# A cross-attention and FFN kernel: projections moved one pipeline step earlier, first pass reordered, second batch's queries projected in the prologue

## The chip, the cores and the metric

The kernel runs on one core of a Trainium2 chip. TensorE multiplies matrices, VectorE and ScalarE read TensorE's results in PSUM, GpSimd works on SBUF alone, and SP issues most DMAs. The metric is the device time of one execution in microseconds; of several runs the median is taken.

## The reference

Eight batches of 256 rows of 256 numbers go through a block of cross attention with 16 heads of 16, and then through a coupled FFN; both are added to the input with a gate.

```
x = x + tanh(g_xattn) * xattn(layernorm(x), ctx, ctx, Wq.., Wk.., Wv.., Wo..)
    q, k, v = proj(layernorm(x)), proj(ctx), proj(ctx)
    softmax(q @ k.T / sqrt(16)) @ v, heads joined, @ Wo.T + bo
x = x + tanh(g_ffn) * ffn(layernorm(x))
    three cycles: tf = coupling_net(out)   # 256 -> 256 -> 128 -> 64 -> 1, gelu
                  out = out + (0.1 + r * (0.7 gf + 0.3 tf - 0.5) * 2) * twist(out)
```

The softmax's maxima are computed, not assumed, and float32 accuracy is kept by splitting operands into a high and a low part.

## The kernel before

A batch passes five stages, A to E, and a step of the main loop (`run_steps`, steps 1 to 9) works on up to five batches at once. `Step.batch` (L82) gives a stage's batch: step minus the stage's place in "ABCDE", so in step s stage A has batch s, B batch s-1, C batch s-2, D and E the next. The first batches' A is done in a prologue.

- **A** transposes the context (`transpose_context`) and the normalised input (`transpose_x`), and projects queries and keys (`project_q`, `project_k`). ScalarE writes the high parts (`q_hi`, `k_hi`), VectorE the low parts (`low_q`, `low_k`, `split_context`), and SP copies both into stacked operands `q_st`, `k_st` (`stack_queries`, `stack_keys`: twelve DMAs a batch). A ring of three holds the stacks; GpSimd fills each of them once (`fill_second`, `fill_third`) before its first use.
- **B** computes scores for the row maxima (`max_product`, L652); VectorE reduces them (`max_of`, L1326), two per score group. The maxima are split (`split_max`: a conversion, L1337, and a difference, L1339), transposed, copied and stored as further rows of `q_st` by SP (`store_max`).
- **C** computes the scores again, less the maxima (`exp_product`, L660), ScalarE takes the exponential, and `times_value_pair` (L719) multiplies by values, 16 matmuls a pair.
- **D** transposes and normalises the outputs (`norm_outputs`), projects them (`project_y`), and forms the new state and its statistics; **E** transposes the state for the FFN (`transpose_state`).

In each step TensorE runs eight score groups, j = 0 to 7, and each group is followed by other pieces in a fixed order written out in `step`. Every engine has such a list with its own waits, and SP a list of DMAs, which start in order. TensorE may overwrite a bank of maxima scores only when VectorE has reduced the pair of the group before (`max_bank_free`). Transposes and projections share three PSUM banks; `USES` (L256) lists what uses which, in order, and `free_bank` waits for the use before.

GpSimd scales the input of every batch but the first (`normalize_input`), from statistics that VectorE made a step earlier (`input_statistics`). It also forms the low parts of batch 1 (`low_second`). In steps 8 and 9 the first FFN products (`products`) stand between the score groups, and the FFN follows as a tail.

## Time and profile before

| | us |
|---|---|
| median of three runs (266.24 to 268.43) | 267.01 |
| the profiled execution's own time | 267.34 |
| its span, first to last instruction | 265.5 |
| TensorE busy (91%) | 241.5 |
| VectorE busy (74%) | 195.3 |
| ScalarE busy (64%) | 168.7 |
| GpSimd busy (47%) | 125.2 |

The chain of work that ended last lies to 77% on TensorE and to 11% on VectorE. By the timeline the prologue lasts until 15.84 us, step 1 until 28.22, step 2 until 50.42, steps 3 to 9 until 194.17, and the FFN tail to the end. A busy TensorE is not one at its peak, since its matmuls overlap.

### The profile page before, as it was taken

To read this page: it belongs to the slowest core of one execution; us is meant where nothing else is said; L and a number is where in the kernel's file an instruction comes from. 1 tells how busy PE (TensorE), PEld (TensorE's weight loads), DVE (VectorE), ACT (ScalarE), POOL (GpSimd) and SP (SyncE) were. 2 spreads that over 40 slices of the span, in tenths; PEclk is the share of its full clock that TensorE was granted. 3 is DMA by queue.
4 is the path that set the end of the run, shared out by engine and by line. 5 is a ranking of instruction groups with operands and counts; after the bars stand their busy time and mean duration, and the time that the engine had idled before them with its cause. 6 is when DMAs were issued, how large, how long until landed. Compare 5 with 4: busy or idle time off the path is not lost.

```text
span 265.5 us, 5723 instructions
## 1 busy us (share of the span) xinstructions
PE 241.5 (91%) x1970; PEld 171.1 (64%) x1970; DVE 195.3 (74%) x478; ACT 168.7 (64%) x362; POOL 125.2 (47%) x166
## 2 busy tenths in 40 slices
PE   7787598999899999999899989999999898999970
PEld 6665365777678777677678657756675666565640
DVE  5589969689889889889869886641411429998885
ACT  2453458567667767767667767587676555656765
POOL 5497959213344253353330240095093599992002
PEclk9999779999999999999999999999999999999996
DMA  5853534524224224205204200000000000000045
GB/s 159 284 192 127 195 102 159 175 85 159 83 86 163 80 84 155 88 7 175 67 7 159 84 2 5 0 6 0 2 0 0 0 2 1 1 0 4 0 139 178
DMA packets 24727, 21.37 MB, mean 80 GB/s; under 512 B 3851, under 2 KB 24667, under 8 KB 24699
## 3 DMA queue, kind: packets, MB, share of 16 engines
q1 hardware_dynamic: 23162, 19.95, 22.5%
q10 hardware_dynamic: 1008, 0.92, 1.0%
q0 software_dynamic: 528, 0.14, 0.4%
q8 instruction: 16, 0.26, 0.4%
q14 instruction: 13, 0.10, 0.1%
HBM read 5.97 MB, written 2.10 MB: 30 GB/s over the span
## 4 chain that ended last, share of the span: by engine, by line
PE 77%; DVE 11%; ACT 4%; issue 3%; DMA 1%; ACTq 1%; POOL 1%; DVEq 1%; POOLq 0%
PE bank L617 18%; PE bank L719 11%; PE bank L652 10%; PE bank L767 9%; PE bank L796 8%; PE bank L611 6%; DVE neg_max L1326 5%; PE bank L660 5%; PE bank L787 4%; PE bank L805 3%; PE bank L745 2%; DMA x<-in_L_xattn_Wq_dram 1%; DVE max_parts L1337 1%; DVE x L1510 1%; PE bank L817 1%
## 5 line engine op out<-in xcount | busy, mean ns | idle before, releaser
L1326 DVE TENSOR_REDUCE neg_max<-bank 128x2 f32<-128x512 f32 x128 | 81.8, 683 | 13.5 <-PE bank L652 13.2
L1132 ACT ACTIVATE probs<-bank 128x512 f32<-128x512 f32 x128 | 69.8, 599 | 22.0 <-PE bank L660 21.5
L652 PE MATMUL bank<-k_st,q_st 63*128 63x256 f32 x256 | 47.6, 315 | 4.8 <-DVE neg_max L1326 2.4
L660 PE MATMUL bank<-q_st,k_st 64*128 64x256 f32 x256 | 47.5, 316 | 0.0
L652 PEld LDWEIGHTS bank<-k_st,q_st 63*128 63x128 f32 x256 | 34.1, 189 | 18.4 <-issue 10.7
L490 POOL TENSOR_TENSOR var_eps<-mean_var_all,eps 128x2 f32<-128x2 f32 x8 | 1.6, 202 | 82.6 <-DVE mean_var_all L1367 82.6
L660 PEld LDWEIGHTS bank<-q_st,k_st 64*128 64x128 f32 x256 | 33.6, 189 | 2.3 <-issue 2.0
L719 PE MATMUL bank<-probs,v_sl 128*32 128x256 f32 x512 | 34.6, 388 | 0.0
L796 PE MATMUL bank<-v_sl,w_sb 128*128 128x512 f32 x48 | 23.6, 614 | 0.5 <-ACT v_sl L1038 0.5
L536 POOL TENSOR_SCALAR xr<-x,mean_var_all,rstd_all 128x256 f32<-128x256 f32 x16 | 22.3, 1401 | 0.0
L719 PEld LDWEIGHTS bank<-probs,v_sl 128*32 128x32 f32 x512 | 13.4, 110 | 10.4 <-ACT probs L1132 0.6
L1030 ACT ACTIVATE q_hi<-bank,bqk 128x256 fp32r<-128x256 f32 x16 | 6.8, 471 | 18.1 <-PE bank L617 16.6
L505 POOL TENSOR_SCALAR xn<-x_in,mean_var,rstd 128x256 f32<-128x256 f32 x14 | 17.0, 1222 | 0.7
L527 POOL TENSOR_SCALAR x2n<-x,mean_var_all,rstd_all 128x256 f32<-128x256 f32 x14 | 17.0, 1223 | 0.7
L541 POOL TENSOR_SCALAR tw<-xr 128x128 f32<-128x128 f32 x32 | 16.9, 551 | 0.7
L617 PE MATMUL bank<-x_t,wq_t 128*128 128x256 f32 x64 | 16.1, 392 | 0.9 <-ACT x_t L1073 0.9
L1038 ACT ACTIVATE v_sl<-bank,b_sb 128x512 f32<-128x512 f32 x24 | 15.2, 687 | 1.7 <-PE bank L787 1.7
L1045 ACT ACTIVATE probs<-bank,b_sb 128x512 f32<-128x512 f32 x12 | 8.2, 687 | 12.5 <-PE bank L796 12.5
L617 PEld LDWEIGHTS bank<-x_t,wq_t 128*128 128x128 f32 x64 | 11.4, 189 | 4.9 <-issue 2.5
L796 PEld LDWEIGHTS bank<-v_sl,w_sb 128*128 128x128 f32 x48 | 8.1, 189 | 9.9 <-issue 6.5
L515 POOL TENSOR_TENSOR x_b<-x_in,bo_bc 128x256 f32<-128x256 f32 x16 | 11.8, 759 | 4.9 <-DVE bo_bc L1289 4.9
L1379 DVE RECIPROCAL rden<-bank 128x16 f32<-128x16 f32 x16 | 4.0, 252 | 11.8 <-PE bank L745 11.8
(205 smaller groups left out, 522.8 us busy)
## 6 DMA issues: line engine op xcount, KB each, us to landing
q_st<-q_hi SPq DMA_DIRECT2D x32, 128.0 KB, 2.1
k_st<-k_hi SPq DMA_DIRECT2D x30, 128.0 KB, 2.1
x_in<-in_x_dram SPq DMA_DIRECT2D x8, 256.0 KB, 2.7
c_in<-in_ctx_dram SPq DMA_DIRECT2D x8, 256.0 KB, 3.2
q_st<-q_lo SPq DMA_DIRECT2D x16, 128.0 KB, 2.1
k_st<-k_lo SPq DMA_DIRECT2D x16, 128.0 KB, 2.1
out_dram<-x SPq DMA_DIRECT2D x4, 256.0 KB, 2.2
out_dram<-x SPq DMA_DIRECT2D x7, 128.0 KB, 1.8
```

The lines of the kernel that those rows point to most:

```text
L505: last = nc.gpsimd.tensor_scalar(xn[:, t, :], x_in[:, a.n(), t, :], mean_var[:, t, 0:1], rstd[:, t:t + 1], ALU.subtract, ALU.mult)
L527: last = nc.gpsimd.tensor_scalar(x2n[:, t, :], x2[:, d.n(), t, :], mean_all[:, d.n(), t:t + 1], rstd_all[:, d.n(), t:t + 1], ALU.subtract, ...
L536: last = nc.gpsimd.tensor_scalar(xr[:, b, t, :], x2[:, b, t, :], mean_all[:, b, t:t + 1], rstd_all[:, b, t:t + 1], ALU.subtract, ALU.mult)
L541: last = nc.gpsimd.tensor_scalar(tw[:, b, :, to * Q:(to + 1) * Q], xr[:, b, :, of * Q:(of + 1) * Q], factor, None, ALU.mult)
L617: last = nc.tensor.matmul(psum, lhs_t, rhs, start=(i == 0), stop=(i == len(pairs) - 1))
L652: return nc.tensor.matmul(psum[:, t * S:(t + 1) * S], q_st[b.ring][rows, j, t * P:(t + 1) * P], k_st[b.ring][rows, j, :], start=True, stop ...
L660: return nc.tensor.matmul(st_bank[e][:, i * S:(i + 1) * S], k_st[c.ring][rows, 2 * g + i, t * P:(t + 1) * P], q_st[c.ring][rows, 2 * g + i ...
L719: last = nc.tensor.matmul(pv_bank[SLOT * i:SLOT * (i + 1), g % 2 * S:(g % 2 + 1) * S], v_sl[:, c.u, t, 4 * g + i, :], probs[:, j % 4, 2 * ...
L767: last = nc.tensor.matmul(uv_psum(n)[:, :], x_part[p % 2][ci][:, k // TC, k % TC * P:(k % TC + 1) * P], w_part[:, ci, :], start=(i == 0), ...
L796: last = nc.tensor.matmul(l2_bank[:, :], w2_sb[:, ci, :], h1[n % 2][:, ci, :], start=(ci == 0), stop=(ci == C - 1))
L1132: nc.scalar.activation(probs[:, j % 4, 2 * e_row:2 * e_row + 2, :].rearrange("p i s -> p (i s)"), st_bank[e_row][:, :], ACT.Exp, scale=DK ...
L1326: nc.vector.tensor_reduce(neg_max[:, j // 4, i, j % 4, :], max_psum(b, j, i)[:, :].rearrange("p (t s) -> p t s", t=TC), AX.X, ALU.max, neg ...
```

## The change

Stage A gets its own lag, -1: step s now projects batch s+1, and batch s's copies (SP) are made in step s from projections of step s-1. Step 7 has no batch left for A, and step 1 gets batch 2. The uses of the PSUM banks are dealt out anew, with new waits where a first use differs. In the prologue the queries of batch 1 are projected too, after VectorE and no longer GpSimd scaled its input. Step 1 has its own list of pieces. Value projections move from the eighth score group to the second, and FFN products of step 8 to groups 2, 3, 4 and 7. GpSimd's fills of the second and third stack are cut into eight pieces each and put elsewhere. `layer3` takes over a wait of `layer4`.

The core of the diff, with lists of the same kind on ScalarE and the smaller waits left out (in a `step`, TensorE's pieces follow the scores of group j, VectorE's its maxima):

```diff
+LAG = {"A": -1, "B": 1, "C": 2, "D": 3, "E": 4}
...
-        lag = STAGES.index(stage)
+        lag = LAG[stage]
...
-            [("c_t", "A", ct_lo_done, 1, 1), ("k", "A", k_lo_done, 2, 2), ("v", "B", v_done, 1, 1)],
-            [("max1", "C", max_t_copied, 2, 2), ("x_t", "A", x_t_copied, 1, 1), ("q", "A", q_lo_done, 2, 2),
-             ("max0", "B", max_t_copied, 2, 1), ("x2_t", "E", state_ready, 2, 2)],
+            [("max1", "C", max_t_copied, 2, 2), ("v", "B", v_done, 1, 1), ("c_t", "A", ct_lo_done, 1, 1),
+             ("k", "A", k_lo_done, 2, 2), ("x2_t", "E", state_ready, 2, 2)],
+            [("x_t", "A", x_t_copied, 1, 1), ("max0", "B", max_t_copied, 2, 1), ("q", "A", q_lo_done, 2, 2)],
...
+                if at is not None and at.base == 0 and name in "qk":
+                    pe.wait_ge(signal, 1)
+                    break
...
+        FIRST_PRODUCTS = (2, 3, 4, 7)
...
@@ SP @@
             def step(st):
...
-                    stack_queries(a, range(C))
-                    stack_keys(a, range(C))
+                    stack_keys(n, range(C))
+                    stack_queries(n, range(C))
                 if b and st.base > 1:
                     store_max(b, 0)
...
@@ GpSimd @@
+            def fill_stacks(u):
+
+                for tile, value, done in ((q_st[u], 0.0, q_zeroed[u]), (k_st[u], 1.0, k_ones[u])):
+                    for h in range(HC):
+                        nc.gpsimd.memset(tile[:, h, :].bitcast(FP32), value).then_inc(done, 1)
...
                 if st.base == 1:
+                    input_scale(At(2))
+                    normalize_input(At(2))
                     low_second(0, o_n, q_hi, q_lo, q_lo_done)
                     low_second(1, x_b, k_hi, k_lo, k_lo_done)
-                if st.base + 1 < B:
-                    n = At(st.base + 1)
+                    fill_stacks(2)
+                if st.base + 2 < B:
+                    n = At(st.base + 2)
                     input_scale(n)
                     normalize_input(n)
...
             input_scale(At(0))
+            pool.wait_ge(xn_done, 1)
+            fill_stacks(1)
             input_scale(At(1))
-            normalize_input(At(1))
-            fill_second()
+            fill_values()
             run_steps(step)
...
@@ TensorE @@
             def layer3(n):
                 pe.wait_ge(g2_done, n + 1)
+                if n == 0:
+                    pe.wait_ge(state_ready, 2 * (B - 1))
...
             def step(st):
...
                     if j == 1:
+                        if b and st.base > 1:
+                            project_v(st, b, 0)
+                            project_v(st, b, 1)
                         if d:
                             transpose_outputs(st, d, 1)
+                    if j == 2 and st.base == LAST:
+                        transpose_state(st, e)
+                    if j == 2 and a and st.base > 1:
+                        transpose_context(st, a)
                     if j == 3:
                         if d:
                             transpose_normed(st, d)
+                        if a and st.base > 1:
+                            transpose_x(st, a)
+                    if j == 4:
+                        if b and st.base > 1:
+                            transpose_max(st, b, 0, "max0")
+                        if a and st.base > 1:
                             project_k(st, a)
...
+                    if j == 7 and a and st.base > 1:
+                        project_q(st, a)
+                    if st.base == 1:
+                        if j == 0:
+                            transpose_weight(3, weight_bank[3])
+                        if j == 1:
+                            project_k(Step(0), At(1))
+                        if j == 3:
+                            transpose_x(st, a)
+                        if j == 4:
+                            project_v(st, b, 0)
+                            project_v(st, b, 1)
+                            transpose_max(st, b, 0, "max0")
+                        if j == 5:
+                            transpose_context(st, a)
+                        if j == 6:
+                            project_q(st, a)
+                        if j == 7:
+                            project_k(st, a)
+                    if st.base == B and j in FIRST_PRODUCTS:
+                        products(0, FIRST_PRODUCTS.index(j))
...
-            transpose_context(Step(1), At(1))
-            transpose_x(Step(1), At(1))
-            transpose_weight(3, weight_bank[3])
+            transpose_context(Step(0), At(1))
+            transpose_x(Step(0), At(1))
+            project_q(Step(0), At(1))
...
@@ VectorE @@
             def step(st):
...
+                    if st.base == 1:
+                        if j == 0:
+                            split_context(At(1))
+                        if j == 5:
+                            input_statistics(At(3))
+                        if j == 6:
+                            split_context(a)
+                    if st.base == 2 and j == 0:
+                        dve.wait_ge(k_lo_done, 4)
+                        low_k(At(2))
...
+                    if j == 1 and 1 < st.base < B:
+                        if st.base == 2:
+                            dve.wait_ge(q_lo_done, 4)
+                        low_q(At(st.base))
                     if j == 2:
                         if d:
                             norm_outputs(d, 1)
-                        if 1 < st.base and st.base + 1 < B:
-                            input_statistics(At(st.base + 1))
-                    if j == 3 and a:
-                        low_q(a)
...
+                        if 1 < st.base and st.base + 2 < B:
+                            input_statistics(At(st.base + 2))
+                    if j == 3 and a and st.base > 1:
+                        split_context(a)
...
+                    if j == 5 and a and st.base > 1:
+                        low_k(a)
...
-            for o in range(C):
-                low_q(At(0), (o,))
-                low_k(At(0), (o,))
+            low_q(At(0), (0,))
+            low_k(At(0), (0,))
+            normalize_input(At(1))
+            low_q(At(0), (1,))
+            low_k(At(0), (1,))
             weight_lo(2)
-            split_context(At(1))
+            input_statistics(At(2))
```

TensorE at the end of the prologue and the beginning of step 1, before and then changed. `ident,x` is a weight's transpose, `x_t,wq_t` the query projection, `ct_hi,wkv_hi` the start of the key projection, `k_st_52,q_st_49` scores (four matmuls a group here).

```order
L603 MATMUL bank<-ident,x 128x128 x4
L611 MATMUL bank<-ident,c_in 128x128 x4
L611 MATMUL bank<-ident,xn 128x128 x4
L603 MATMUL bank<-ident,x 128x128 x4
L652 MATMUL bank<-k_st_52,q_st_49 128x256 x8
L617 MATMUL bank<-x_t,wq_t 128x256 x4
L652 MATMUL bank<-k_st_52,q_st_49 128x256 x8
L617 MATMUL bank<-ct_hi,wkv_hi 128x256 x2
```

```order
L621 MATMUL bank<-ident,x 128x128 x4
L629 MATMUL bank<-ident,c_in 128x128 x4
L629 MATMUL bank<-ident,xn 128x128 x4
L635 MATMUL bank<-x_t,wq_t 128x256 x4
L670 MATMUL bank<-k_st_52,q_st_49 128x256 x4
L621 MATMUL bank<-ident,x 128x128 x4
L670 MATMUL bank<-k_st_52,q_st_49 128x256 x4
L635 MATMUL bank<-ct_hi,wkv_hi 128x256 x2
```

The query projection of batch 1 now stands ahead of the first scores, and its key projection ahead of the third and fourth score groups.

VectorE in step 4, from the second to the fifth pair of maxima (`neg_max`), before and then changed. `rden` and `o_n` are the normalised outputs, `stats` and `mean_var` the input's statistics.

```order
L1264 TENSOR_TENSOR ct_lo<-bank,ct_hi 128x512
L1326 TENSOR_REDUCE neg_max<-bank 128x2 x2
L1379 RECIPROCAL rden<-bank 128x16
L1383 TENSOR_TENSOR o_n<-bank,rden 128x2x128
L1345 BN_STATS stats<-x_in 128x6 x2
L1350 BN_AGGR mean_var<-stats 128x2 x2
L1326 TENSOR_REDUCE neg_max<-bank 128x2 x2
L1372 SCALAR_TENSOR_TENSOR q_lo<-bank,bqk,q_hi 128x256 x2
L1337 CAST max_parts<-neg_max 128x16
L1339 TENSOR_TENSOR max_parts<-neg_max,max_parts 128x16
```

```order
L1411 SCALAR_TENSOR_TENSOR q_lo<-bank,bqk,q_hi 128x256 x2
L1363 TENSOR_REDUCE neg_max<-bank 128x2 x2
L1418 RECIPROCAL rden<-bank 128x16
L1422 TENSOR_TENSOR o_n<-bank,rden 128x2x128
L1384 BN_STATS stats<-x_in 128x6 x2
L1389 BN_AGGR mean_var<-stats 128x2 x2
L1363 TENSOR_REDUCE neg_max<-bank 128x2 x2
L1301 TENSOR_TENSOR ct_lo<-bank,ct_hi 128x512
L1374 CAST max_parts<-neg_max 128x16
L1376 TENSOR_TENSOR max_parts<-neg_max,max_parts 128x16
```

The query split and the context split changed places; outputs and statistics stay between the third and fourth pair.

SP in step 4, before and then changed: one batch's loads, copies and stores of maxima.

```order
L320 DMA x_in<-in_x_dram 128x2x256
L324 DMA c_in<-in_ctx_dram 128x2x256
L340 DMA q_st_50<-zeros 2x8x256
L329 DMA q_st_50<-q_hi 32x4x256 x4
L329 DMA q_st_50<-q_lo 32x4x256 x2
L329 DMA k_st_53<-k_hi 32x4x256 x4
L329 DMA k_st_53<-k_lo 32x4x256 x2
L366 DMA q_st_49<-max_t 2x8x128 x4
```

```order
L332 DMA x_in<-in_x_dram 128x2x256
L336 DMA c_in<-in_ctx_dram 128x2x256
L341 DMA k_st_53<-k_hi 32x4x256 x4
L341 DMA k_st_53<-k_lo 32x4x256 x2
L352 DMA q_st_50<-zeros 2x8x256
L341 DMA q_st_50<-q_hi 32x4x256 x4
L341 DMA q_st_50<-q_lo 32x4x256 x2
L378 DMA q_st_49<-max_t 2x8x128 x4
```

The same DMAs stand there, keys first; what they wait for is now made a step earlier.

## Rows read from the trace of the kernel before

**Rows 1.** Busy time by step, steps 1 to 8: stretch, its length, engines, PEclk.

```profile
core 0: us, PE busy (x) PEld busy (x) DVE busy (x) ACT busy (x) POOL busy (x), PEclk, DMA share, GB/s
15.84:28.22 12.38, 9.09 (x66) 6.94 (x66) 11.96 (x24) 4.68 (x12) 10.38 (x14) 1.00 0.41 141
28.22:50.42 22.20, 19.63 (x163) 13.71 (x164) 17.10 (x34) 12.90 (x27) 15.08 (x24) 0.85 0.48 149
50.42:70.67 20.25, 19.25 (x197) 14.36 (x196) 18.89 (x47) 13.58 (x28) 4.89 (x7) 1.00 0.40 133
70.67:90.24 19.57, 19.57 (x198) 14.61 (x198) 17.41 (x42) 13.61 (x31) 7.97 (x10) 1.00 0.33 111
90.24:110.28 20.04, 19.68 (x200) 14.66 (x199) 17.82 (x43) 14.63 (x35) 8.05 (x10) 1.00 0.33 109
110.28:130.68 20.40, 19.62 (x198) 14.62 (x199) 18.10 (x45) 14.55 (x33) 8.21 (x11) 1.00 0.24 82
130.68:150.28 19.60, 19.60 (x200) 14.64 (x200) 15.78 (x33) 13.64 (x31) 4.56 (x6) 1.00 0.25 84
150.28:172.45 22.17, 21.47 (x196) 14.85 (x195) 15.86 (x33) 14.83 (x33) 4.72 (x6) 1.00 0.01 3
```

**Rows 2.** Timeline at the end of step 6, SP and TensorE: start, length, engine, work.

```profile
125.81 2.41 SPq L329 DMA_DIRECT2D k_st<-k_lo  x2
128.26 1.13 SPq L366 DMA_DIRECT2D q_st<-max_t  x2
...
130.68 0.35 PE L652 MATMUL bank<-k_st,q_st 63*128 63x256 f32 x1 [0.78 <-issue]
```

**Rows 3.** Chain of waits, steps 3 and 5: start, length, what.

```profile
69.67 1.00 issue
...
95.52 1.00 PE bank L719 x16
96.52 1.92 PE bank L617 x8
99.13 0.59 PE bank L611 x4
...
103.70 1.61 PE bank L617 x12
```

**Rows 4.** Timeline of VectorE in step 6, third to fifth maxima.

```profile
115.50 1.28 DVE L1326 TENSOR_REDUCE neg_max<-bank 128x2 f32<-128x512 f32 x2
116.70 0.25 DVE L1379 RECIPROCAL rden<-bank 128x16 f32<-128x16 f32 x1
...
118.14 0.25 DVE L1350 BATCH_NORM_AGGREGATE mean_var<-stats 128x2 f32<-128x6 f32 x2
118.94 1.29 DVE L1326 TENSOR_REDUCE neg_max<-bank 128x2 f32<-128x512 f32 x2 [0.55 <-PE bank L652]
...
122.83 0.68 DVE L1264 TENSOR_TENSOR ot_lo<-bank,ot_hi 128x512 fp32r<-128x512 f32 x1
```

**Rows 5.** Timeline of all engines where the prologue ends.

```profile
14.31 0.63 PE L611 MATMUL bank<-ident,c_in 128*128 128x128 f32 x4 [1.58 <-DVE k_lo L1372]
...
15.46 0.59 ACT L1073 COPY x_t<-bank 128x512 f32<-128x512 f32 x1
...
15.84 0.74 PE L652 MATMUL bank<-k_st,q_st 63*128 63x256 f32 x8
...
16.38 3.88 DVE L1326 TENSOR_REDUCE neg_max<-bank 128x2 f32<-128x512 f32 x6
```

**Rows 6.** The same timeline, GpSimd and VectorE in step 1 and after it.

```profile
22.46 1.43 POOL L457 TENSOR_TENSOR k_lo<-x_b,k_hi 128x256 fp32r<-128x256 f32 x2 [1.21 <-ACT x_b L1089]
...
27.33 1.81 POOL L460 MEMSET q_st<- 128x2048 f32 x1
...
28.11 2.80 DVE L1337 CAST max_parts<-neg_max 128x16 fp32r<-128x16 f32 x1
...
29.08 1.80 POOL L461 MEMSET k_st<- 128x2048 f32 x1
```

**Rows 7.** DMA issues of the page: what, times, size, us to landing.

```profile
x_in<-in_x_dram SPq DMA_DIRECT2D x8, 256.0 KB, 2.7
```

More of the change, by code:

```diff
@@ L274, in free_bank @@
                 at = Step(st.base + (i - back) // len(order)).batch(stage)
+                if at is not None and at.base == 0 and name == "max1":
+                    continue
+                if at is not None and at.base == 0 and name in "qk":
+                    pe.wait_ge(signal, 1)
+                    break
+                if at is not None and at.base == 1 and name in "qk":
+                    pe.wait_ge(full_done["qk".index(name)], C)
+                    break
                 if at is not None:
@@ L280, in max_bank @@
         def max_bank(at, use):
+            if use == "max1" and at.base == 0:
+                return pv_bank
             return misc[1] if use == "max0" and at.base == B - 1 else misc[bank_of(use)]
@@ L394, in step @@
             def step(st):
-                a, b, c = st.batch("A"), st.batch("B"), st.batch("C")
-                a = a if st.base >= 2 else None
+                b, c = st.batch("B"), st.batch("C")
+                n = At(st.base) if 2 <= st.base < B else None
                 if c:
@@ L399, in step @@
                 if st.base == 1:
+                    load(At(3))
                     stack_queries(At(1), (0,))
@@ L715, in times_values @@
                     pe.wait_ge(v_done, c.count(1, 1))
+                if j == 0 and c.base == 0:
+                    pe.wait_ge(max_t_copied, 2)
                 if j % 4 == 0 and (c.base > 0 or j):
@@ L931, in _ @@
             transpose_weight(1, weight_bank[1])
-            transpose_context(Step(0), At(0))
-            transpose_x(Step(0), At(0))
+            transpose_context(Step(-1), At(0))
+            transpose_x(Step(-1), At(0))
             pe.wait_ge(wq_copied, 1)
@@ L1161, in step @@
                             copy_outputs(c, 0)
-                        if b:
+                        if b and st.base > 1:
                             copy_max(b, 0, "max0")
-                    if j == 6 and st.base == 1:
-                        copy_values(b)
+                        if a and st.base > 1:
+                            split_k(a)
                     if j == 7:
@@ L1168, in step @@
                             copy_state(e, misc[bank_of("x2_t")])
-                        if b and st.base > 1:
-                            copy_values(b)
+                        if a and st.base > 1:
+                            split_q(a)
+                    if st.base == 1:
+                        if j == 0:
+                            copy_weight(3, weight_bank[3])
+                        if j == 1:
+                            split_k(At(1))
+                            copy_full(1, x_b, misc[bank_of("k")])
+                        if j == 3:
+                            copy_x_t(a)
+                        if j == 4:
+                            copy_values(b)
+                            copy_max(b, 0, "max0")
+                        if j == 5:
+                            copy_context(a)
+                        if j == 6:
+                            split_q(a)
+                        if j == 7:
+                            split_k(a)
                     if st.base == B:
```

119 lines of the change are left out of this document (38 added, 81 removed).

## The prediction

> **What bounds the kernel now.** I read the table by steps first, then the chain of waits, then the timelines at three places. In the table the reader is to see that TensorE fills steps 4 and 7 to the last hundredth (19.57 of 19.57 us, 19.60 of 19.60) and steps 3, 5 and 6 but for 0.4 to 1.0 us, while VectorE has 15.8 to 18.9 us of work in the same steps [rows 1]. So steady steps are bound by TensorE, with VectorE close behind. Step 1 is the reverse: VectorE is busy 11.96 of 12.38 us, TensorE 9.09. Step 2 is 22.20 us at a mean granted clock of 0.85; between levels of 1.0 and 0.5 (2.4 and 1.2 GHz) that is 30% of the step, 6.7 us, at the lower level, after an end of step 1 and a start of step 2 in which TensorE mostly waited.
>
> At the end of a step the reader is to look at SP's queue. In step 6 the last key copies are issued until 128.22, only then the two rows of maxima until 129.39, and TensorE starts step 7 at 130.68 after 0.78 us idle [rows 2]. The chain has the same wait of 1.00 us at 69.67, the end of step 3 [rows 3].
>
> **The change, part by part.**
>
> *Step ends.* With a batch's projections made a step before their copies, SP's twelve copies (keys first now, then queries, behind the same two loads) wait for nothing late in the step, and the maxima are stored long before the next step asks. Against the floor of 19.57 us, steps 3, 5 and 6 are 0.7, 0.5 and 0.8 us longer [rows 1], and step 3 lacks 0.3 us or more of work, so its wait of 1.0 counts. Gain 1.0 + 0.5 + 0.8 = **-2.3 us**. What is late next is VectorE.
>
> *VectorE inside steps 3 to 5.* Statistics of the input stay behind the third pair of maxima, but the query projection (1.92 us [rows 3]) no longer stands there on TensorE; two sets of transposes do, which take 0.6 us each, or 0.5 where the next work overlaps the end [rows 3]. From the third to the fifth score group TensorE then needs two score groups of 0.7 [rows 5], one value product of 1.00 and three transposes: 3.9 to 4.2 us. VectorE needs, from the third group on, 0.54 us until its maximum can start [rows 5], 1.20 for the pair, 1.69 for the normalised outputs and the statistics [rows 4], and 0.66 for the first maximum of the fourth group: 4.1 us for the first bank and 4.7 for the second, which TensorE wants 0.25 us after the first. Stall 0.25 to 0.55 us; I take 0.55, since a transpose's end is hidden by whatever follows it. In the trace of before VectorE stood idle 0.55 us at this place [rows 4]: the slack is gone. Three steps have statistics here (the load stands in the queue behind the stored maxima, some 3.8 us into the step, and lands 2.7 us later [rows 7], about 1 us before it is wanted: nothing). Steps 3 and 4 also begin with VectorE 1 us late from the gate and bias work at the ends of steps 2 and 3, which fell into slack; 0.9 us for both, between 0 and 1.5. Sum 3 x 0.55 + 0.9 = **+2.6 us**.
>
> *Prologue, steps 1 and 2.* Transposes of the second batch no longer wait 1.58 us for the last `k_lo` [rows 5]; its input, scaled by VectorE, is there by then (rstd comes about 11.6; two scalings, 0.74 us at the first batch, plus at most one GpSimd fill). So the copy of `x_t` moves from 15.46 to 14.5 and ends at 15.1. But the query projection now stands ahead of the first scores: 15.1 + 1.92 = 17.1 instead of 15.84. VectorE starts at 17.6 and has in step 1 sixteen maxima (9.6 us at 1.20 a pair), two context splits (0.6 each, as the split at 122.83 [rows 4]), statistics (1.1) and a split of maxima (0.4), and stands idle 1.0 us because the third scores come behind the key projection, which itself needs the split context: it ends near 31.0. TensorE's last key projection waits for the second context split at 29.9 and ends at **31.6**, where step 2 starts, against 28.22. Step 2 then has 16.8 us of TensorE work at full clock (before: the same kinds of work) and waits of 1.05 us at its start (keys of the third batch are split there before the values may be projected), 0.45 at the fifth scores, 0.9 and 0.35 at the seventh and eighth, where no output projection covers the maxima: 19.55 us, to 51.15. Before: 50.42. **+0.7 us**, with one more batch projected.
>
> In this walk the split of the first half's maxima meets GpSimd's sixteen fills. GpSimd's last `k_lo` difference ended at 22.46 + 1.43 = 23.89 in the trace of before [rows 6] and hangs on the key projection, which stays where it was (19.5 to 21.1); the fills now follow at once, and the conversion is due at 24.05. A fill of an eighth costs at least 1.80/8 = 0.23 us, sixteen 3.6 to 4.5. Before, the conversion at 28.11 took 2.80 us: it was held through the rest of one fill and all of the next, to 30.88, and got in although a third followed [rows 6]. Below: 0.2 us, one piece. Above: 4 us, all sixteen. I take 0.4, two pieces, as that row waited over one boundary and got in at the second; inside step 1 the other terms absorb it. The Trainium skill (SBUF — State Buffer, "SBUF: two separate sides") states that the pair of ports shared by VectorE and GpSimd is locked for a whole instruction and that whoever starts first has it. By that rule the conversion would get in after one piece, and the sum would not change by more than 0.2 us; the row speaks against it, since a second fill went ahead of a conversion that had waited 0.97 us.
>
> *Step 7* has no batch to project: two transposes, 1.92 and 1.61 us [rows 3], 4.7 us in all, leave 14.9 of 19.60. VectorE's 15.78 us of busy time lose a context split and a key split (1.4). With both near 15 us, hand-offs at the fourth and eighth maxima and the residual cost about 1.2: 16.1. **-3.5 us**, between -4.7 and -2.5.
>
> *Steps 8 and 9.* Values are projected before the first FFN product, which thus no longer waits for its split input: of 1.1 us of waits in step 8's 22.17 [rows 1] I keep 0.75, as VectorE enters late: **-0.35**. In step 9 the transposes of the state (0.59 us, price of [rows 3]) filled a wait for the second FFN input; now they stand behind it: **+0.55**. The remaining bank swaps, the moved wait of `layer3` and the filler order of step 8 have work or long-finished signals in front of them: nothing.
>
> **Sum**: -2.3 + 2.6 + 0.7 - 3.5 - 0.35 + 0.55 = -2.3 us. The profiled execution took 267.34 us, so 265.0; the median of the runs is 0.33 below that execution, so **264.7 us**. About 1% (2.7 us) is what a measurement tells from no change here.
>
> **Rivals.**
> (1) *The fills hold the conversion to their end* (slower). One mechanism in step 1, deciding if the conversion is not let in for more than about 2 us: 3.6 us more, and with TensorE idle that long the clock falls as before; 6.7 us at half level with TensorE waiting for a third of it cost 2.2. 264.7 + 5.8 = 270.5 us. For: the 2.80 us row. Against: it did get in between two fills.
> (2) *VectorE keeps up*: if the transposes take their longer time and the late starts are absorbed, 2.1 us of the 2.6 go: 262.6 us. For: VectorE was never what TensorE waited for in steps 4 to 7. Against: 0.55 us of idle time against a cover of 1.92 us taken away.
> (3) *The clock falls anyway*: my walk leaves TensorE waits of 1.2 us each in step 1; 264.7 + 2.2 = 266.9 us.
> (4) *The change doesn't do what it says*: step ends stay, because the stores of maxima land late anyway, 264.7 + 2.3 = 267.0 us.
>
> **How the numbers follow.** Chances: forecast 0.38, (1) 0.18, (2) 0.24, (3) 0.12, (4) 0.08. The forecast's own spread, from the bounds on step 7 and on the late starts, is 263.5 to 266.0. The range 261.8 to 268.5 holds all but (1) and the tail of (2). Faster by over 1% (under 264.3) is nearly all of (2) and 0.14 of the forecast: 0.37. Slower by over 1% (over 269.7) is (1): 0.18. Within 1%: 0.45.
>
> **What would show it.** Right: steps 4 to 6 end with no wait before the next scores, VectorE has no idle time before the fourth maxima and TensorE a gap of some 0.6 us before the fifth scores in steps 3 to 5; step 7 takes about 16 us; step 2 starts near 31.6 at a clock of 1.0. The first conversion of maxima shows which of 0.4 and 4 us it waits. Wrong: step 2 starting before 30 or after 33, step 7 over 17.5, or a VectorE that waits for the input's load.

## The result, and the profile after

The changed kernel takes 271.65 us (median of six runs, 269.96 to 273.06), beside 266.62 us for the kernel before on the same chip: a ratio of 1.018, with a 95% interval of 1.014 to 1.021. It is slower by 1.8%, outside the range of the prediction (261.8 to 268.5), and near the 270.5 of rival (1). The profiled execution took 271.64 us, with a span of 269.8.

First the table by steps, as [rows 1] (stretch, its length, busy time of each engine with its count, PEclk, DMA share, GB/s), of the changed kernel:

```profile
17.05:35.75 18.70, 13.92 (x91) 10.73 (x91) 16.09 (x25) 6.35 (x15) 12.86 (x28) 0.91 0.40 131
35.75:58.52 22.77, 19.15 (x163) 13.96 (x162) 14.97 (x35) 13.36 (x29) 12.09 (x20) 0.93 0.42 128
58.52:78.56 20.04, 19.66 (x195) 14.22 (x194) 18.08 (x41) 13.05 (x26) 4.75 (x6) 1.00 0.33 108
78.56:98.53 19.97, 19.72 (x201) 14.54 (x200) 17.96 (x47) 14.28 (x32) 8.11 (x10) 1.00 0.34 110
98.53:118.48 19.95, 19.73 (x200) 14.53 (x199) 17.52 (x41) 14.28 (x32) 8.06 (x10) 1.00 0.33 109
118.48:137.98 19.50, 19.50 (x199) 14.45 (x198) 16.79 (x38) 14.14 (x32) 4.72 (x6) 1.00 0.25 85
137.98:154.56 16.58, 15.40 (x171) 10.86 (x171) 14.09 (x32) 11.77 (x24) 4.72 (x6) 1.00 0.30 100
154.56:176.35 21.79, 21.37 (x196) 14.92 (x196) 16.02 (x34) 15.09 (x36) 4.72 (x6) 1.00 0.01 2
176.35:198.47 22.12, 20.88 (x162) 13.50 (x161) 6.70 (x18) 16.20 (x36) 11.24 (x15) 1.00 0.01 3
```

The second number of each line, set beside [rows 1], gives the whole account. The prologue is 1.21 us longer (first scores at 17.05 instead of 15.84), step 1 6.32, step 2 0.57. Steps 3 to 6 together are 0.80 shorter, step 7 is 3.02 shorter, step 8 0.38 shorter, step 9 0.40 longer (22.12 against the 21.72 from 172.45 to 194.17), and the tail is the same. The sum is +4.30 us, which is the difference of the spans, 269.8 - 265.5. So from step 3 on the change gains 3.8 us, and 8.1 us are lost before step 3, where the prediction had 0.7.

Now step 1, from the timeline of the same kernel (start, length, engine, line, work; in brackets the idle time before and what ended it), to be read beside [rows 6]:

```profile
23.96 2.08 POOL L458 MEMSET q_st<- 128x256 f32 x8
...
24.27 3.82 DVE L1374 CAST max_parts<-neg_max 128x16 fp32r<-128x16 f32 x1
...
25.98 2.08 POOL L458 MEMSET k_st<- 128x256 f32 x8
...
28.40 0.28 PE L756 MATMUL bank<-ident,max_parts 128*32 128x128 f32 x1 [3.08 <-DVE max_parts L1376]
```

The conversion (the first half of the split of the maxima, 16 numbers a row) starts at 24.27 and ends at 28.09, with the last of GpSimd's sixteen fills (28.06). TensorE waits 3.08 us for the split. The prediction had 0.4 us here. In step 2 the same timeline has a second stop:

```profile
43.70 0.75 DVE L1384 BATCH_NORM_STATS2 stats<-x_in 128x6 f32<-128x256 f32 x2 [1.84 <-DMA x_in<-in_x_dram]
...
45.68 0.35 PE L670 MATMUL bank<-k_st,q_st 63*128 63x256 f32 x1 [2.06 <-DVE neg_max L1363]
```

VectorE waits 1.84 us for the load of batch 4's input, the maxima behind it in its queue come late, and TensorE waits 2.06 us for a free bank. And twice the granted clock falls, to the lower of its two levels, 1.2 GHz (the same columns as the table by steps):

```profile
30.03:33.45 3.42, 3.42 (x12) 2.52 (x8) 3.35 (x9) 0.29 (x1) 1.41 (x3) 0.50 0.35 120
47.10:50.51 3.41, 3.41 (x21) 2.66 (x13) 0.97 (x2) 0.94 (x3) 3.41 (x6) 0.50 0.49 165
```

Each fall comes after one of the two stops. In the first, the query projection (eight matmuls, 1.92 us at [rows 3]) takes 3.5 us.

### The profile page after: what moved, and what is told of

It reads as the page before. It is cut to its first block, busy times and chain, and to the rows that moved or that the text cites. A ratio compares the mean times of both kernels' runs of the same rounds, so it can differ in the third digit from the quotient of the medians.

```text
span 269.8 us, 5753 instructions
## 1 busy us (share of the span) xinstructions
PE 243.3 (90%) x1970; PEld 172.1 (64%) x1970; DVE 195.6 (73%) x480; ACT 168.8 (63%) x362; POOL 124.0 (46%) x192
## 4 chain that ended last, share of the span: by engine, by line
PE 77%; DVE 10%; ACT 6%; issue 2%; DMA 2%; ACTq 1%; DVEq 0%; SPq 0%; POOL 0%; POOLq 0%
PE bank L635 20%; PE bank L739 10%; PE bank L670 10%; PE bank L789 9%; PE bank L818 8%; PE bank L678 4%; PE bank L809 4%; PE bank L629 4%; DVE neg_max L1363 3%; PE bank L766 2%; PE bank L829 2%; DMA x_in<-in_x_dram 2%; PE bank L957 2%; DVE max_parts L1374 1%; DVE x L1559 1%
## 5 line engine op out<-in xcount | busy, mean ns | idle before, releaser
L670 PE MATMUL bank<-k_st,q_st 63*128 63x256 f32 x256 | 47.0, 309 | 6.0 <-DVE neg_max L1363 4.2
L670 PEld LDWEIGHTS bank<-k_st,q_st 63*128 63x128 f32 x256 | 33.0, 185 | 20.5 <-issue 13.3
L678 PEld LDWEIGHTS bank<-q_st,k_st 64*128 64x128 f32 x256 | 32.7, 185 | 2.5 <-issue 2.4
L635 PE MATMUL bank<-x_t,wq_t 128*128 128x256 f32 x64 | 17.7, 421 | 2.4 <-ACT x_t L1101 2.4
L635 PEld LDWEIGHTS bank<-x_t,wq_t 128*128 128x128 f32 x64 | 12.5, 207 | 5.2 <-ACT x_t L1101 1.7
L519 POOL TENSOR_SCALAR xn<-x_in,mean_var,rstd 128x256 f32<-128x256 f32 x12 | 14.6, 1222 | 0.6
L504 POOL TENSOR_TENSOR var_eps<-mean_var,eps 128x2 f32<-128x2 f32 x8 | 1.6, 195 | 25.7 <-DVE mean_var L1389 25.7
```

Source lines behind the costliest of these rows:

```text
L635: last = nc.tensor.matmul(psum, lhs_t, rhs, start=(i == 0), stop=(i == len(pairs) - 1))
L670: return nc.tensor.matmul(psum[:, t * S:(t + 1) * S], q_st[b.ring][rows, j, t * P:(t + 1) * P], k_st[b.ring][rows, j, :], start=True, stop ...
L678: return nc.tensor.matmul(st_bank[e][:, i * S:(i + 1) * S], k_st[c.ring][rows, 2 * g + i, t * P:(t + 1) * P], q_st[c.ring][rows, 2 * g + i ...
```

## The experiments

Line numbers differ a little between the kernels below, as each edit adds or drops lines. The experiments ran on several chips, on which the medians of the kernel before were 266.5 to 267.3 us. Each ratio is to the kernel before on the same chip; a difference between the times of two kernels can be off by up to about 0.8 us, so the lengths of steps are the firmer comparison.

**1. The fills behind the split.** GpSimd waits for the first split before it starts the sixteen fills.

```diff
+                    pool.wait_ge(max_parts_done, 1)
                     fill_stacks(2)
```

> The changed kernel, with GpSimd's sixteen fills of the third stack put behind a wait for the first split of the maxima, so that VectorE's conversion in step 1 (3.82 us in the changed kernel) runs with no fill beside it. Theory A (the back-to-back fills hold the conversion, TensorE stands 3.08 us and the clock then falls from 30.03 to 33.45): the conversion takes about 0.17 us, TensorE's stop before the transposed maxima shrinks from 3.08 us to under 0.8, step 2's first scores move from 35.75 to between 31 and 32.5 (the lower end if the fall of the clock goes as well), and the time from 271.65 to 266.5 to 268.5 us. The second fall of the clock, at 47.10, stays in some place, since what causes it by this theory (the late load) is untouched. Theory B (step 1 is long because four lists of projections were moved into it, and the conversion's wait only lies beside that): step 2 still starts within 1 us of 35.75 and the time stays within 1 us of 271.65.

Measured: 267.39 us, ratio to the kernel before 0.998 (0.994 to 1.001); 4.3 us less than the changed kernel. The timeline of this run shows the conversion and the first eight fills, released by the split:

```profile
24.75 0.17 DVE L1375 CAST max_parts<-neg_max 128x16 fp32r<-128x16 f32 x1
...
25.24 2.08 POOL L458 MEMSET q_st<- 128x256 f32 x8 [0.74 <-DVE max_parts L1377]
```

The table by steps of the same run, steps 1 and 2:

```profile
17.53:32.16 14.63, 12.13 (x90) 9.55 (x90) 12.71 (x26) 6.24 (x15) 11.93 (x26) 1.00 0.47 156
32.16:54.61 22.45, 18.92 (x163) 13.33 (x162) 14.84 (x35) 13.36 (x29) 13.07 (x23) 0.92 0.46 135
```

The conversion takes 0.17 us, step 1 14.63 us instead of 18.70, and its clock stays at 1.00. Theory A holds, and theory B falls: the four lists of projections did not make step 1 long. Step 2 keeps its stop (1.96 us) and one fall of the clock.

**2. The fills at their place, with pauses.** Each fill waits for the one before.

```diff
                     for h in range(HC):
+                        if u == 2 and h > 0:
+                            pool.wait_ge(done, h)
                         nc.gpsimd.memset(...)
```

> The changed kernel, with the sixteen fills at their place, but each of them waiting for the one before, so that GpSimd stops for a moment between two pieces. Theory A (VectorE's conversion is let in only where GpSimd pauses; a queue of fills without a pause keeps it out until the last): the conversion takes 0.2 to 0.7 us, one or two pieces of 0.26 us, step 2 starts between 31 and 33, and the time is within 1 us of the run in which the fills come after the split, 266.5 to 269. Theory B (the conversion is kept out as long as GpSimd has fills to do, paused or not, because two engines share the memory's width): the conversion takes 3.8 us or more, as the fills now take longer, and the time is 271.5 to 273.

Measured: 266.27 us, ratio 0.997 (0.993 to 1.000). The timeline of this run, eight of the fills and the conversion:

```profile
24.17 2.90 POOL L460 MEMSET q_st<- 128x256 f32 x8
...
24.49 0.40 DVE L1376 CAST max_parts<-neg_max 128x16 fp32r<-128x16 f32 x1
```

The table by steps of the same run, step 2, and the stop of TensorE in it, from the timeline:

```profile
32.02:53.22 21.20, 17.72 (x163) 12.81 (x162) 14.81 (x34) 13.37 (x29) 13.78 (x24) 1.00 0.52 143
```

```profile
41.81 0.35 PE L672 MATMUL bank<-k_st,q_st 63*128 63x256 f32 x1 [1.92 <-DVE neg_max L1365]
```

The same sixteen fills, 39% slower in all (2.90 against 2.08 us for eight), now let the conversion in after 0.23 us of waiting: 0.40 us. That this is the number which the prediction took is chance, as its fills had no pauses. A fill takes 0.31 us in both kernels; in the changed kernel one starts every 0.25 us, before the last has ended, and here every 0.37 us, which leaves a pause of some 0.06 us (worked out from the eight). Theory A holds, and theory B falls: what holds the conversion is not that GpSimd has fills to do, but that they follow without a pause. The time is 0.2 us under theory A's range: step 2 has a stop of 1.92 us, as in the run before, yet in this profile the clock does not fall. Step 2 is 1.25 us shorter than there, which prices one fall.

**3. The loads of x a step earlier.** The load of batch 4 is issued at the end of step 1 (34.63) instead of in step 2 (38.97). The fills stay.

```diff
...
                     stack_keys(At(1), (1,))
+                    load_x(At(4))
                 if n:
                     if n.base + 2 < B:
-                        load(At(n.base + 2))
+                        load_c(At(n.base + 2))
...
+                if n and n.base + 3 < B:
+                    load_x(At(n.base + 3))
```

> The changed kernel, with the loads of x (not those of the context) issued one step earlier: that of batch 4 at the end of step 1 instead of in step 2 behind the stores of maxima. The fills stay as they are. Theory C (VectorE's in-order wait for this load, 1.84 us at 43.70, stops TensorE for 2.06 us and the clock falls at 47.10 in consequence): both stops go, step 2 shrinks from 22.77 us to between 19.8 and 21 us (the lower end if the clock stays up), and the time falls by 1.8 to 3.3 us to 268.3 to 269.9 us. Theory D (the load is only the last of several things that are late there, first of all the copies of batch 2's keys and queries, and the clock falls anyway after step 1): step 2 stays within 0.7 us of 22.77, the time within 1 us of 271.65.

Measured: 268.63 us, ratio 1.007 (1.003 to 1.010), 3.0 us less than the changed kernel. Steps 1 and 2 in the table by steps of this run:

```profile
17.53:36.24 18.71, 13.94 (x92) 10.57 (x91) 16.09 (x25) 6.36 (x15) 12.87 (x28) 0.91 0.41 132
36.24:55.68 19.44, 17.72 (x164) 12.80 (x163) 14.98 (x35) 13.28 (x29) 12.13 (x20) 1.00 0.54 159
```

Step 1 keeps its 18.7 us and its fall, step 2 loses both stop and fall: 19.44 instead of 22.77 us, a little under theory C's range. Theory C holds, and theory D falls.

**4. Both mends.** Edits 1 and 3 together.

> The changed kernel with both mends: the fills of the third stack behind the first split of the maxima, and the loads of x one step earlier. Apart they gave 267.39 (that is 4.3 below 271.65) and 268.63 us (3.0 below), and each profile still had one fall of the clock. Theory G (two separate stops, each with its own loss): the losses add, 264.0 to 264.8 us; step 2 starts at 31.9 to 32.4, step 3 at 51.2 to 52, and the clock falls nowhere before the end. Theory H (the stops stand in for one another, as a batch that comes later into step 2 finds its load landed): the second mend gives under 1 us beside the first, 266.4 to 267.4 us. The forecast of the change without its miss was a start of step 3 at 51.15 and a time of 264.7.

Measured: 264.18 us, ratio 0.989 (0.986 to 0.992). Steps 1 and 2 in the table by steps of this run:

```profile
17.14:31.77 14.63, 12.13 (x90) 9.55 (x90) 12.71 (x26) 6.25 (x15) 11.93 (x26) 1.00 0.46 155
31.77:51.20 19.43, 17.72 (x164) 12.80 (x164) 14.88 (x35) 13.29 (x29) 13.12 (x23) 1.00 0.59 170
```

Theory G holds: the losses add. Experiment 1 took 4.07 us from step 1 and experiment 3 took 3.33 us from step 2, and here both steps have the shorter lengths, at a clock of 1.00. Without the two stops step 2 starts at 31.77 and step 3 at 51.20; the prediction had 31.6 and 51.15.

**5. The kernel before without its collision.** Its two large fills held a conversion too [rows 6]; here they wait for that split.

```diff
+                    pool.wait_ge(max_parts_done, 2)
                     fill_third()
...
```

> The kernel before, with its two whole fills of the third stack put behind a wait for the second split of the maxima, the conversion that took 2.80 us beside them (28.11). Theory A: the conversion takes about 0.2 us, step 3's first scores move from 50.42 to between 46 and 48, and the time from 266.6 to 262.5 to 264.5 us; the comparison of the two versions without the collision then says what the rest of the change is worth. Theory B (the conversion's wait lies beside the copies of batch 1's stacks, which step 2 waits for anyway): under 1 us, 265.6 to 267.

Measured: 264.99 us, ratio 0.989 (0.985 to 0.993). The time lies between the ranges of both theories. The conversion takes 0.17 us, but step 3 starts at 49.36 instead of 50.42, later than the 46 to 48 that theory A expected. The clock still falls, as a stretch of the table by steps of this run shows:

```profile
29.89:36.72 6.83, 6.83 (x39) 4.36 (x38) 4.30 (x10) 3.21 (x7) 6.42 (x12) 0.50 0.60 180
```

TensorE had stood 1.73 us from 21.45 and 1.47 us from 26.64. So the comparison that the edit was made for ends even: without stops of its own (experiment 4) the change gives 0.989 of the kernel before, and the kernel before without the collision 0.989 as well, each with an interval of some 0.4% to either side.

**6. The statistics two groups later.** Edit 1, and VectorE's input statistics moved from the third to the fifth score group.

```diff
                     if j == 2:
                         if d:
                             norm_outputs(d, 1)
-                        if 1 < st.base and st.base + 2 < B:
-                            input_statistics(At(st.base + 2))
...
                     if j == 4 and d:
                         split_normed(d)
+                    if j == 4 and 1 < st.base and st.base + 2 < B:
+                        input_statistics(At(st.base + 2))
```

> The changed kernel with the fills of the third stack behind the first split, and VectorE's statistics of the next input two score groups later in steps 2 to 5 (behind the split of the normed outputs instead of behind the second normalising of the outputs); the loads stay where they are. Theory I (steps 3 to 5 are 0.45 us longer than step 6 because the statistics stand in the way of the maxima of the third and fourth group; VectorE has 0.95 us idle two groups later): steps 3 to 5 take 19.5 to 19.7 us instead of 19.95 to 20.05, which is 0.9 to 1.4 us together, and as the load is asked for 3 us later, step 2 loses its wait of 1.8 us as well: 263.0 to 264.8 us. Theory J (TensorE itself is the limit of these steps, busy 19.7 of 20.0 us): steps 3 to 5 stay within 0.1 us, and only the load's wait goes: 264.5 to 265.7 us.

Measured: 263.78 us, ratio 0.987 (0.984 to 0.990). Steps 2 to 5 of this run:

```profile
32.43:51.90 19.47, 17.75 (x164) 12.82 (x163) 14.86 (x35) 13.28 (x29) 12.06 (x22) 1.00 0.51 156
51.90:71.66 19.76, 19.49 (x196) 14.15 (x195) 18.40 (x41) 12.97 (x26) 6.01 (x9) 1.00 0.34 110
71.66:91.16 19.50, 19.50 (x199) 14.47 (x199) 18.13 (x46) 14.14 (x32) 8.29 (x10) 1.00 0.35 112
91.16:110.67 19.51, 19.51 (x201) 14.45 (x200) 17.66 (x41) 14.16 (x32) 8.33 (x10) 1.00 0.34 111
```

Theory I holds: steps 4 and 5 reach the 19.50 us that step 6 has in the changed kernel (step 3 stays 0.06 us above the expected range). TensorE's busy time of 19.7 us shrinks with them, so part of the wait had been counted as busy. The statistics' stall is 0.28 + 0.47 + 0.44 = 1.19 us in three steps. Step 2 (19.47 us) loses its wait for the load too, since it is asked for later.

**7. All three edits.**

> The changed kernel with all three edits: fills behind the first split, loads of x one step earlier, statistics two score groups later. Theory I: within 0.5 us of the run without the earlier loads, 262.8 to 264.6 us, as the statistics ask for the load only after it has landed in both; about 1 us below the run with the two mends alone. Theory J: within 0.4 us of the run with the two mends alone. This is the version that should beat the kernel before (266.6 to 267.0) by over 1% and the kernel before with its own collision mended (264.99) by a little.

Measured: 262.99 us, ratio 0.985 (0.983 to 0.988), 1.2 us below experiment 4, as theory I has it, and 0.8 us below experiment 6, where it had at most 0.5.

**8. Which form is held.** The fills untouched; the first half of the split as a reduction over one element instead of a copy.

```diff
-                nc.vector.tensor_copy(hi, nm)
+                nc.vector.tensor_reduce(hi, nm.unsqueeze(3), AX.X, ALU.max)
```

> The changed kernel with its fills untouched, but the first half of the split written as a reduction over one element (one operand from the on-chip memory) instead of a conversion copy; the second half stays a subtraction of two operands from that memory. Theory K (what the fills keep out are the forms that take the shared path to the memory, the copy and the subtraction of two operands, as the normalising with 1.27 instead of 0.74 us and the subtraction of 0.54 instead of 0.17 us suggest): the reduction takes 0.2 us, the subtraction behind it is held until the last fill at 28.06, and the time stays within 1 us of 271.65. Theory L (the fills keep out every read of that memory by VectorE): the reduction itself is held 3.8 us. Theory M (only the copy is kept out): neither is held, and the time is that of the run with the fills moved, 267.4.

Measured: 266.75 us in one run. The timeline of this run, the fills and both halves of the split:

```profile
24.30 2.08 POOL L458 MEMSET q_st<- 128x256 f32 x8
...
24.62 0.17 DVE L1374 TENSOR_REDUCE max_parts<-neg_max 128x16 fp32r<-128x16 f32 x1
24.87 0.17 DVE L1376 TENSOR_TENSOR max_parts<-neg_max,max_parts 128x16 fp32r<-128x16 f32 x1
...
26.33 2.08 POOL L458 MEMSET k_st<- 128x256 f32 x8
```

Both halves of the split run beside the fills at full speed: theory M, not K, on which I had leaned. The fills kept out the copy, but neither a reduction nor a subtraction with two operands from SBUF, the on-chip memory. Nor is every copy kept out. In the prologue of the changed kernel one that reads PSUM (`bank`) runs beside fills of the same kind, while a normalising that reads SBUF meets another fill (timeline):

```profile
6.57 2.08 POOL L458 MEMSET q_st<- 128x256 f32 x8 [0.83 <-DVE xn L1440]
...
7.79 0.68 DVE L1318 COPY wq_t<-bank 128x512 f32<-128x512 f32 x1
...
8.59 2.09 POOL L458 MEMSET k_st<- 128x256 f32 x8
...
11.55 0.96 POOL L461 MEMSET v_sl<- 128x1024 f32 x1
...
11.70 1.27 DVE L1440 TENSOR_SCALAR xn<-x_in,mean_var,rstd 128x256 f32<-128x256 f32 x2
```

The copy from PSUM takes 0.68 us, as in the kernel before (from 7.50), where no GpSimd work stands beside it. The normalising takes 1.27 us, against 0.74 at 5.77 without a fill, so copies seem not to be the only form that a fill delays; no run takes that fill away.

**9. VectorE's context split in the prologue.** All three edits, and batch 1's `split_context` moved out of step 1 into VectorE's idle time before the first scores.

```diff
-                        if j == 0:
-                            split_context(At(1))
...
+            split_context(At(1))
             input_statistics(At(2))
             run_steps(step)
```

> The version with all three edits (262.99 us), and VectorE's subtraction for batch 1's context moved from step 1, behind the first maxima, to the end of the prologue, where VectorE waits 1.85 us for the first scores. Theory N (the key projection of batch 1 waits for this subtraction at 18.55 to 19.59 and everything in step 1 is late by it): the stop of 1.04 us before the key projection goes, step 2 starts 0.6 to 1.0 us earlier relative to the first scores (14.63 us after them now), and the time is 262.0 to 262.5. Theory O (step 1 is set by VectorE's sixteen maxima and two splits, so that a projection that comes earlier only waits later): step 1 keeps 14.4 to 14.7 us and the time 262.8 to 263.2.

Measured: 261.85 us, ratio 0.983 (0.980 to 0.986): the best version. Step 1 in the table by steps of this run:

```profile
17.30:30.85 13.55, 12.10 (x90) 9.56 (x90) 12.12 (x25) 6.26 (x15) 12.41 (x27) 1.00 0.50 171
```

Step 1 is 1.08 us shorter than in experiment 7 (14.63). Theory N holds; time and step went 0.1 us beyond its ranges.

**10 and 11. Products of the last step one group later**, on the version of experiment 7 and on that of experiment 9.

```diff
-                    if st.base == LAST and 1 <= j < 1 + TP:
-                        products(1, j - 1)
+                    if st.base == LAST and 2 <= j < 2 + TP:
+                        products(1, j - 2)
...
-                        if 1 <= j < 1 + TP:
-                            copy_uv(1, j - 1)
+                        if 2 <= j < 2 + TP:
+                            copy_uv(1, j - 2)
```

> The version with all three edits, and in the last attention step (step 9) the second pair's four products one score group later (groups 2 to 5 instead of 1 to 4), so that TensorE does not stand 1.12 us for their split input at 171.04 (the step's stop in the changed kernel too). Theory P (TensorE has work of its own that can run in that time): step 9 shrinks by 0.6 to 1.1 us, 261.9 to 262.5 us. Theory Q (the score groups ahead wait for ScalarE's exponentials, 1.08 us a group with the copies between them, so the stop only changes its place): within 0.3 us, 262.7 to 263.3.

> The version with all three edits and both of the moves in this call. If both theories N and P hold, the gains add: 260.9 to 262.0 us. If O and Q hold, it stays at 262.8 to 263.3.

Measured: 264.77 us (0.995; 0.992 to 0.997) and 264.07 us (0.991; 0.988 to 0.994), each about 2 us worse than its base: theory P falls, and the loss is more than theory Q allowed. TensorE in the timeline of step 9, in the first of the two runs:

```profile
172.73 0.50 PE L688 MATMUL bank<-q_st,k_st 64*128 64x256 f32 x4 [1.12 <-ACT probs L1169]
...
187.63 0.74 PE L799 MATMUL bank<-uv_hi,q_hi 128*128 128x512 f32 x2 [1.09 <-DVE q_lo L1439]
```

The stop moved onto ScalarE's exponentials, as theory Q has it, and a second one appeared, which neither theory had: the third pair's split now comes late.

**12. GpSimd's gate loads later.** The kernel of experiment 2, with the six loads of the gates' parameters moved from the end of step 1 into step 2. The load of x keeps its place in SP's queue.

```diff
                     fill_others()
-                    load_gates()
                 if st.base == 2:
+                    load_gates()
                     load_ffn()
```

> The changed kernel with a pause between GpSimd's fills (266.27 us, step 2 of 21.20 us with TensorE's stop of 1.92 us for the load of x), and GpSimd's six loads of the gates' parameters issued in step 2 behind its normalised input instead of at the end of step 1; the load of x keeps its place. The load of batch 4 takes 4.6 to 4.7 us here and 5.3 in the kernel before, where every later load of x takes 2.7 to 2.9; in both kernels the gate loads were issued just ahead of it (36.0 to 39.5 in the changed kernel, the load at 39.0). Theory R (the small scattered gate loads hold it up): the load takes 2.7 to 3.2 us, VectorE's wait and TensorE's stop go, step 2 takes 19.4 to 19.8 us, the time is 264.2 to 265 us. Theory S (the copies that SP issues right behind it share the engines with it): the load still takes 4.4 us or more, step 2 stays within 0.4 us of 21.2, and the time within 0.7 us of 266.3. The gates are then wanted late in step 2, and a new wait at its end would show there under either theory.

Measured: 264.39 us, ratio 0.992 (0.990 to 0.995), where experiment 2 had 0.997 and 266.27 us. The DMA issues of experiment 2 show batch 4's load of x so (what, size, us to landing); it is 4.7 in the changed kernel:

```profile
x_in<-in_x_dram SPq DMA_DIRECT2D x1, 256.0 KB, 4.6
```

The DMA issues of this run, the same load:

```profile
x_in<-in_x_dram SPq DMA_DIRECT2D x1, 256.0 KB, 2.7
```

And step 2 in the table by steps of this run:

```profile
31.78:51.23 19.45, 17.74 (x163) 12.81 (x163) 14.81 (x34) 13.27 (x29) 13.66 (x24) 1.00 0.52 156
```

Theory R holds: with no gate loads around it, the same load lands in 2.7 us, both wait and stop are gone, and step 2 is 1.75 us shorter than in experiment 2. Theory S falls, since SP's copies stand behind it in both kernels.

## Why the prediction was wrong

*The conversion: the step that failed first.* "I take 0.4, two pieces, as that row waited over one boundary and got in at the second" was 3.82 us, all sixteen pieces. The row [rows 6] shows a conversion that ended with the second fill, and I read a rule of boundaries out of it, though the second was also the last large one. In the changed kernel boundaries alone did not let the conversion in, and in experiment 2 a pause did. With the clock's fall the hold cost 4.07 us of step 1 (18.70 against 14.63). Rival (1) had the mechanism, with 5.8 us as its price, 1.7 us too high. That the result lies near its 270.5 is luck: it had nothing for the late load below, which made up the difference. Why the conversion of [rows 6] got in ahead of the third, small fill, which starts at 30.82 without a pause either, is not settled.

The Trainium skill (SBUF — State Buffer, "SBUF: two separate sides") says that a VectorE instruction in a two-port mode takes the port pair that it shares with GpSimd, that one with two on-chip inputs meets only such GpSimd work as reads that memory, and that whoever starts first keeps the pair for the whole instruction. The runs agree with the first two parts, if the copy works in such a mode, which no run here shows: beside fills, which read nothing, the copy was held (3.82 us) and the subtraction was not (0.17 us in experiment 8), while beside GpSimd's own subtraction, which reads SBUF, it took 0.54 us in the kernel before (at 22.70). By the last part, as the prediction put it, the conversion would get in after one piece. There the measurement decides: a conversion that waited from the second of sixteen fills on was not let in between any two of them.

*The load of x in step 2: a term put at nothing.* The words "about 1 us before it is wanted: nothing" were worked out for steps 3 to 5, and held there. The timeline of the changed kernel shows the load in step 2, then the load and the statistics that read it in step 3:

```profile
38.97 0.40 SPq L332 DMA_DIRECT2D x_in<-in_x_dram  x1
...
62.38 0.40 SPq L332 DMA_DIRECT2D x_in<-in_x_dram  x1
...
66.46 0.74 DVE L1384 BATCH_NORM_STATS2 stats<-x_in 128x6 f32<-128x256 f32 x2
```

In step 3 the load is issued 3.82 us into the step and lands 2.7 us later, 1.4 us before it is wanted. But step 2 has statistics too, and its walk in the prediction lists four waits and none for a load. There the load is issued 3.22 us into the step, takes 4.7 us, and is wanted 6.1 us into the step, 1.84 us before the statistics can start. At 2.7 us, the median over eight loads in [rows 7], it would just have been in time. The one load of the trace of before that stood at this place, batch 4's, took 5.3 us, as the DMA issues of the kernel before show:

```profile
x_in<-in_x_dram SPq DMA_DIRECT2D x1, 256.0 KB, 5.3
```

There, too, GpSimd's gate loads ran just ahead. Stop and fall together cost 3.3 us of step 2 (22.77 against 19.43 in experiment 4). The two steps that failed thus make 7.4 us, where the whole time was 7.0 us above the forecast. "A VectorE that waits for the input's load" was among the signs named for a wrong prediction.

*The clock.* Step 2 "at full clock" did not hold in the changed kernel (0.93). It held without the load's stop (1.00 in experiments 3, 4 and 12), and in experiment 2's profile even with it. Rival (3), a fall from TensorE's small waits in step 1 alone, did not come: waits of over 1 us (1.38 at the end of the prologue, 1.05 in step 1) are there in experiment 4, and the clock stays up.

*The rest of the walk to step 3 came close.* First scores at 17.05 (forecast 17.1); with the stops taken away step 1 takes 14.63 us (14.5) and step 2 19.43 (19.55). Experiment 4 gave 264.18 us, beside the forecast of 264.7; that this is so close is in part luck, as the misses below, 1.1 us too high and 0.5 us too low, partly cancel.

*Step ends and VectorE.* The forecast was -2.3 and +2.6 for steps 3 to 6, a sum of +0.3; measured was -0.80 (1.1 us better). The step ends went as said: SP's last stores and TensorE at the end of step 6 in the timeline of the changed kernel, as [rows 2]:

```profile
131.66 1.13 SPq L378 DMA_DIRECT2D q_st<-max_t  x2
...
137.98 0.38 PE L670 MATMUL bank<-k_st,q_st 63*128 63x256 f32 x1
```

The maxima are issued 5 us ahead, and TensorE starts step 7 without idle time. The stall by the statistics was 1.19 us instead of 1.65 (experiment 6); the gap that TensorE shows before the fifth scores is 0.23 to 0.25 us in the changed kernel, not 0.6. The late starts, for which I took 0.9, cost 0.26 if they are what step 3 keeps over step 4 in experiment 6 (19.76 against 19.50); no run takes them away alone.

*Steps 7 to 9.* -3.02 us (forecast -3.5), -0.38 (-0.35) and +0.40 (+0.55). Step 7 is 0.5 us longer than forecast; the term that I had guessed in it is the 1.2 us for hand-offs, which no run takes apart.

## What to carry to other kernels

A filler on GpSimd was free only where no VectorE copy within SBUF came due while it ran: 0.17 us alone, 3.82 us beside sixteen fills. Cutting the filler into pieces did not help without a pause between them (with one, 0.40 us), so put it behind the copy, or write the copy in a form that is not held (0.17 us as a reduction). A transfer's time is read at its own place in the trace, with what runs beside it there, and not from a median. When a change that should pay in every step comes out slower, set the lengths of the steps side by side first: here two stops in steps 1 and 2, worth 7.4 us, hid a gain of 3.8 us in the steps behind. And mend the same fault in the kernel that you compare with: without its own collision the kernel before came out even with the mended change (0.989 each).

## What was not expected of the hardware

Six loads on GpSimd's queue, one of 128 KB and five of 0.5 KB, issued from 1.2 us before a 256 KB load on SP's queue on, brought that load from 2.7 (experiment 12) to 4.6 us (experiment 2); from 3.0 us before it on, 4.7 us in the changed kernel.

A TensorE stop of about 2 us is followed by a fall of the clock in some executions and not in others: with the stop at the same place, the profile of experiment 1 has one (stop 1.96 us), those of experiment 2 (1.92) and of experiment 8 (2.36) none. The ten runs of experiment 1 bear that out: the four shortest (265.81 to 266.63 us) had a mean clock of 0.989 to 0.991, and of the six others (267.38 to 267.99) five had 0.983 to 0.986. Of the ten of experiment 2, the two longest (267.39 and 267.71) had 0.983 and 0.984, the others 0.989 to 0.991. What decides it was not found.
